# A GRU with a mixture of experts beside it: the variance's 1/sqrt with tokens on partitions, and GpSimd's long operations begun at the h of a step

## The chip, the cores and the metric

The kernel runs on one core of a Trainium2 chip. A core has TensorE (PE, matrix products), VectorE (DVE), ScalarE (ACT), GpSimd (POOL) and SyncE (SP, which issues transfers); each runs its own list of instructions in order, and they meet only through semaphores. The metric is the device time of one execution in microseconds, the median of several; less is better.

## What is computed

The reference is a chain of three parts over 16 images of 3,168 tokens with 64 channels. Cut to what matters here:

```python
h = jnp.concatenate([swin(x), txt], axis=1)              # two window-attention blocks
h = h + bigru(layernorm(h))                              # see below
h = h + moe(layernorm(h))

def bigru(x):                                            # 3168 dependent steps, both directions
    xn = layer_norm(x)
    r = sigmoid(xt_r + gh_r); z = sigmoid(xt_z + gh_z)   # gh = h @ w_hh.T + b_hh
    n = tanh(xt_n + r * gh_n); h_new = (1 - z) * n + z * h
    g = sigmoid(concat(fwd, rev) @ gate_w.T + gate_b)
    return (g * fwd + (1 - g) * rev) @ out_w.T + out_b + x

def layernorm(x): return (x - mean(x)) / sqrt(var(x) + 1e-5)
def moe(t):                                              # 8 experts, the two best of each token
    return t + sum(combine[:, e:e+1] * (gelu(t @ w1[e] + b1[e]) @ w2[e] + b2[e]) for e in range(8))
```

## The kernel before

Channels stand on partitions: 128 partitions are 64 channels of two halves (of the batch, or of the two directions of the GRU), and tokens run along the free dimension. The attention part comes first, then a short normalization pass, then the function `recur`, in which the change lies. It holds two things at once.

**The recurrence.** 3,168 steps in 198 iterations of `IT` = 16 steps. A step is a ring over three engines. ACT takes the sigmoids as tanh from PSUM (`g_rz`, line 1236). DVE runs a scan over `g_rz` in SBUF and the bank `g_G` in PSUM (`g_pre_n`, line 1356); ACT makes the tanh `g_n` (1240). DVE makes z·h twice, as float16 and as float32 (`g_zh`, 1362 and 1363), and the rounding rest (1365), then (1-z)·n in the same way (`g_zn`, 1367, 1368, 1370), and last h itself (`g_h`, 1373), whose semaphore is `h_ready`. PE adds each of these halves into the gates of the next step as it comes: 9 small matmuls from `g_zh`, 9 from `g_zn` (line 1070). A step here is counted from the start of its scan.

**The mixture**, a pipeline for everything after the GRU, works on tiles of 16 tokens of each direction and 16 images (128 x 256 values). A tile can start when both directions have reached its tokens, so it runs only in the second half of the steps: from iteration `FIRST` = 100 on, 98 iterations with steps and 4 after the last step. A table of numbers, `AT_...`, gives each piece of work of a tile its due time in steps: a piece with number `at` is done by its engine behind its part of step `at % 16`, in iteration `at // 16` after the tile's first. So in each iteration each engine does every piece once, for two to four tiles at a time, and the order on each engine is the recurrence's part of a step, then the mixture's pieces of that step. GpSimd has no part of the recurrence and is held by nothing but its inputs.

Around the change, in due steps (mod 16) of the kernel before:

- PE: the mean of squares `m_A<-m_sq,m_mean` (a 128 x 256 product, behind step 1), which leaves the variance of a token on all 64 partitions of its channels; `m_U` and `m_W` (the experts' first layer and the spread of the combine weights) behind steps 3, 7, 11, 15; `m_Y` (second layer) behind 2, 6, 10, 14; the transposes of `m_comb` (line 1197) behind 8.
- ACT: the variance out of PSUM (`m_var`, 1248, step 2), two scaled copies of it (`m_vs`, 1254 and 1257, steps 3 and 7).
- DVE: a first guess of 1/sqrt by integer arithmetic (`m_rs`, 1426, step 3).
- POOL: two Newton steps on that guess, of four operations each over 128 x 256 (lines 1533, 1535, 1537, 1539: due at steps 3 and 8), the three products of the normalization (1547, 1550, 1553: step 10), `m_dif` and `m_both` (1517, 1518, step 5, in two halves), `m_gate` and `m_mix` (1558, 1560: step 6), ranks of the experts (1489 to 1498: step 14), the chosen pair (1502 to 1511: step 2), and `m_part`, `m_comb` (1523, 1525: step 7).

Of the kernel before, what the change touches and what calls it, by code (L numbers as in the profile page):

```python
# [847 lines left out]
def recur(nc, consts, hist, wih, whh, gvec, xparts, gru_w, out_w, router, wexp, b2w, sel_c, mvec, low_c, rank_c, resid, out):  # L848
# [5 lines left out]
    with ExitStack() as ctx:  # L854
# [213 lines left out]
        def _(pe):  # L1068
# [66 lines left out]
            def mixture(i, odd, j):  # L1135
# [25 lines left out]
                if n is not None:  # L1161
# [531 lines left out]
```

## Time and profile before

| what | us |
|---|---|
| median of 3 runs | 9145.3 |
| lowest and highest | 9139.25, 9149.15 |
| the profiled execution, its own time | 9137.85 |
| span of its records | 9136.0 |
| first scan of the recurrence, from the span's start | 3491.7 |
| last scan | 9070.8 |

The profile is of one execution; the columns of its views are explained with the rows. Up to 3.49 ms the attention part and the normalization run, then the recurrence alone, from about 5.98 ms on the recurrence with the mixture beside it, and from 9.07 ms the mixture's last tiles without it. "Busy" is the time in which an engine has an instruction under way; PE's ends are modelled, so a busy PE is not PE at its peak. The granted clock is a share of 2.4 GHz: 0.50 is the lower level, 1.2 GHz.

### The profile page before, as it was taken

How to read it: one execution, taken by the hardware profiler on the slowest of the kernel's cores; microseconds unless marked ns; L12 is line 12 of the kernel's file. 1: busy time of each engine (PE TensorE's matmuls, PEld its weight loads, DVE VectorE, ACT ScalarE, POOL GpSimd, SP SyncE). 2: the span in 40 equal slices, each digit the busy share in tenths (PEclk: the TensorE clock that was granted, in tenths of full speed). 3: DMA queues.
4: the chain of work that ended last, by engine and by line, in shares of the span. 5: the costliest groups of instructions: out<-in, count | busy, mean ns of one | idle time of the engine just before them, and what ended most of it. 6: DMA issues, size and time to landing. Idle time of an engine off the chain costs nothing.

```text
span 9136.0 us, 304193 instructions
## 1 busy us (share of the span) xinstructions
PE 7585.4 (83%) x108937; PEld 4814.0 (53%) x108937; DVE 6705.7 (73%) x30668; ACT 5230.8 (57%) x15394; POOL 3130.1 (34%) x3998
## 2 busy tenths in 40 slices
PE   7888888888888546777777777789999999999998
PEld 4555554455555213444444444456666666666665
DVE  6777776777777556666666666678888888888886
ACT  6777777677777554444444444445555555555554
POOL 4555554555555100000000000034444444444444
PEclk9999999999999765555555555555555555555555
DMA  0000000000000241000000000011111111111110
GB/s 22 12 13 12 13 12 16 14 21 19 19 19 20 77 129 45 11 10 11 10 11 10 11 10 11 10 24 25 25 25 25 25 24 25 25 25 25 24 25 22
DMA packets 610239, 208.46 MB, mean 23 GB/s; under 512 B 426976, under 2 KB 609424, under 8 KB 609696
## 3 DMA queue, kind: packets, MB, share of 16 engines
q1 hardware_dynamic: 609824, 202.09, 8.9%
q8 instruction: 362, 5.93, 0.3%
q14 instruction: 53, 0.43, 0.0%
HBM read 98.30 MB, written 103.55 MB: 22 GB/s over the span
## 4 chain that ended last, share of the span: by engine, by line
PE 39%; DVE 15%; ACT 5%; issue 3%; POOL 0%; DMA 0%; SPq 0%; DVEq 0%; POOLq 0%; ACTq 0%
PE g_G L1070 28%; DVE g_pre_n L1356 5%; ACT g_rz L1236 5%; PE m_A L1137 4%; PE m_Y L1137 4%; DVE g_zh L1365 3%; DVE g_zh L1362 2%; DVE g_zn L1370 2%; DVE g_zn L1368 1%; PE m_U L1137 1%; PE m_B L1137 1%; DVE g_zh L1363 1%; DVE g_zn L1367 1%; PE m_W L1137 1%; DVE m_hm L1460 0%
## 5 line engine op out<-in xcount | busy, mean ns | idle before, releaser
L1070 PE MATMUL g_G<-g_zh,g_wz 128*128 128x16 f16 (+1 forms) x28503 | 1625.9, 184 | 716.3 <-DVE g_zh L1362 612.3
L1236 ACT ACTIVATE g_rz<-g_G 128x32 f32<-128x32 f32 x3168 | 633.2, 200 | 2681.3 <-PE g_G L1070 2675.4
L1070 PEld LDWEIGHTS g_G<-g_zh,g_wz 128*128 128x128 f16 x28503 | 1328.7, 110 | 1555.2 <-DVE g_zh L1362 1211.0
L1070 PE MATMUL g_G<-g_zn,g_wh 128*128 128x16 f16 (+1 forms) x28503 | 1587.4, 181 | 129.7 <-DVE g_zn L1370 106.4
L1356 DVE TENSOR_TENSOR_SCAN g_pre_n<-g_rz,g_G 128x32 f32<-128x32 f32 x3168 | 700.0, 221 | 1188.2 <-ACT g_rz L1236 1163.3
L1070 PEld LDWEIGHTS g_G<-g_zn,g_wh 128*128 128x128 f16 x28503 | 1187.1, 105 | 277.2 <-DVE g_zn L1370 163.0
L484 POOL TENSOR_TENSOR s<-s,mx 128x784 f32<-128x784 f32 x512 | 866.4, 1692 | 945.7 <-DVE mx L568 917.1
L1517 POOL TENSOR_TENSOR m_dif<-m_fw,m_rv 128x128 f32<-128x128 f32 x198 | 89.8, 453 | 2947.7 <-DMA m_rv<-hist 2932.0
L1238 ACT ACTIVATE g_omz<-g_rz,g_half_s 128x16 f32<-128x16 f32 x3168 | 974.6, 308 | 103.7 <-ACT g_rz L1236 0.6
L1070 PE MATMUL g_G<-g_x,g_wi 128*128 128x128 f16 x3564 | 979.9, 330 | 0.0
L491 POOL TENSOR_TENSOR pn<-ex,rc 128x784 f32<-128x784 f32 x512 | 771.5, 1507 | 467.9 <-DVE rc L576 467.9
L1365 DVE TENSOR_TENSOR g_zh<-g_zh 128x16 f16<-128x16 f32 x3168 | 797.5, 252 | 108.1
L574 DVE TENSOR_REDUCE sm<-ex 128x16 f32<-128x784 f32 x512 | 493.2, 963 | 408.6 <-ACT ex L404 408.6
L1370 DVE TENSOR_TENSOR g_zn<-g_zn 128x16 f16<-128x16 f32 x3168 | 664.7, 210 | 108.3
L1240 ACT ACTIVATE g_n<-g_pre_n 128x16 f32<-128x16 f32 x3168 | 684.6, 216 | 5.9 <-DVE g_pre_n L1356 5.9
L260 PE MATMUL T<-ident,pn 128*128 128x128 f32 x4096 | 657.0, 283 | 18.3 <-ACT pt L412 5.2
L260 PEld LDWEIGHTS T<-ident,pn 128*128 128x128 f32 x4096 | 450.9, 141 | 396.8 <-issue 325.5
L412 ACT ACTIVATE pt<-T 128x392 f32<-128x392 f32 x1024 | 516.2, 504 | 180.4 <-PE T L260 177.0
L1368 DVE TENSOR_TENSOR g_zn<-g_n,g_omz 128x16 f32<-128x16 f32 x3168 | 604.5, 191 | 0.0
L1070 PEld LDWEIGHTS g_G<-g_x,g_wi 128*128 128x128 f16 x3564 | 360.0, 117 | 433.3 <-issue 391.3
L1367 DVE TENSOR_TENSOR g_zn<-g_n,g_omz 128x16 f16<-128x16 f32 x3168 | 570.2, 180 | 0.4 <-ACT g_n L1240 0.4
L1363 DVE SCALAR_TENSOR_TENSOR g_zh<-g_rz,g_h 128x16 f32<-128x16 f32 x3168 | 555.5, 175 | 0.0
(230 smaller groups left out, 14467.3 us busy)
## 6 DMA issues: line engine op xcount, KB each, us to landing
hist<-g_h SPq DMA_DIRECT2D x396, 64.0 KB, 2.0
m_res<-resid SPq DMA_DIRECT2D x198, 64.0 KB, 1.9
m_rv<-hist SPq DMA_DIRECT2D x396, 32.0 KB, 2.0
m_fw<-hist SPq DMA_DIRECT2D x396, 32.0 KB, 2.0
out<-m_y SPq DMA_DIRECT2D x198, 64.0 KB, 1.6
tok<-xo SPq DMA_DIRECT2D x64, 196.0 KB, 2.0
b_x<-tok SPq DMA_DIRECT2D x56, 224.0 KB, 3.1
resid<-b_res SPq DMA_DIRECT2D x56, 224.0 KB, 2.0
```

Of the source, the lines that this page charges most:

```text
L260: last = nc.tensor.transpose(T[:, j * 128:(j + 1) * 128], pn[(k - AV_LAG) % R][:, at:at + 2, :].rearrange("p h k -> p (h k)"), ident[:])
L484: TT(s2[k % R][:], s1[k % R][:], mx[k % R][:].unsqueeze(2).broadcast_to([128, HW, WT]), ALU.subtract).then_inc(shifted, 1)
L491: TT(pn[i][:, :, 0:WT], ex[i][:], rc[i][:].unsqueeze(2).broadcast_to([128, HW, WT]), ALU.mult).then_inc(probs, 1)
L1070: return nc.tensor.matmul(dst, a, b, start=start, stop=True, skip_group_check=True)
L1137: return nc.tensor.matmul(dst, a, b, start=start, stop=stop, skip_group_check=True)
L1236: A(rz[:, :, :, 1], RZ[u][:, :, j, :], ACT.Tanh, scale=0.5 * unscale).then_inc(rz_ready, 1)
L1238: A(omz[:], rz[:, 1, :, 1], ACT.Identity, scale=-0.5 * HSCALE, bias=half_s[:])
L1240: A(n_[:], pre_n[:, :, 1], ACT.Tanh, scale=unscale).then_inc(n_ready, 1)
L1356: V.tensor_tensor_scan(pre_n[:].rearrange("p b e -> p (b e)"), rz[:, 0].rearrange("p b e -> p (b e)"), NX[u][:, j].rearrange("p b e -> p ( ...
L1365: V.tensor_tensor(zh2[:], zh[:], zh1[:], ALU.subtract).then_inc(zh2_ready, 1)
L1368: V.tensor_tensor(zn[:], n_[:], omz[:], ALU.mult).then_inc(zn_ready, 1)
L1370: V.tensor_tensor(zn2[:], zn[:], zn1[:], ALU.subtract).then_inc(zn2_ready, 1)
```

## The change

**The 1/sqrt is made with tokens on partitions.** The mean of squares becomes two matmuls with `m_sq` as the stationary side and two columns of `m_mean` as the moving one: the result has 128 tokens on partitions and four columns in all. `m_var`, the guess, both `m_vs` and all eight Newton operations are then 128 x 4 instead of 128 x 256, and the Newton operations stand in one run behind step 3. To bring the result back, ACT widens it to 128 x 256 (`m_wide_rs`, behind step 7), PE transposes that in two matmuls into `m_B` (`AT_RSTD`, behind step 8), and ACT copies it to SBUF as `m_rs` (`AT_KEEP_RSTD`, behind step 10).

**GpSimd's long operations are each held for the h of a step.** A new helper makes POOL wait for `h_ready` of the step that the operation is due at, and each of them has a due step of its own: ranks 15, 0, 1; `m_dif` 5 and `m_both` 6, now one operation over both halves each; `m_gate` 7 and `m_mix` 8; the normalization 11, 12, 13. The short operations have no such wait. The copy of the combine weights (`AT_CT`) goes from step 10 to 11.

```diff
-AT_DIFFER, AT_VAR, AT_GUESS, AT_NEWTON, AT_RESCALE, AT_NEWTON_2, AT_NORM = 5, 18, 19, 19, 23, 24, 26
+AT_DIFFER, AT_ADD, AT_PART, AT_BLEND = 5, 6, 7, 8
+AT_VAR, AT_GUESS, AT_NEWTON, AT_WIDEN, AT_RSTD, AT_KEEP_RSTD, AT_NORM = 18, 18, 19, 23, 24, 26, 27
...
-                    mm(A_[:, 0:TW], mean[:], sq[:]).then_inc(on["var_ready"], 1)
+                    for c in (0, 1):
+                        last = mm(A_[:, 2 * c:2 * c + 2], sq[:, 128 * c:128 * c + 128], mean[:, 0:128:C])
+                    last.then_inc(on["var_ready"], 1)
+                n = due(i, AT_RSTD, j)
+                if n is not None:
+                    pe.wait_ge(on["widened"], n + 1)
+                    pe.wait_ge(on["cen_kept"], n + 1)
+                    for c in (0, 1):
+                        last = nc.tensor.transpose(B_[:, TW + 128 * c:TW + 128 * c + 128],
+                                                   wide_rs[:, 2 * c:2 * c + 2].rearrange("p a c -> p (a c)"), ident[:])
...
-                    A(vs[0][:], var[:], ACT.Copy, scale=FIRST_NEWTON[0]).then_inc(on["var_scaled"], 1)
-                n = due(i, AT_RESCALE, j)
-                if n is not None:
-                    A(vs[1][:], var[:], ACT.Copy, scale=NEWTON[0] * HSCALE).then_inc(on["var_rescaled"], 1)
+                    A(vs[0][:], var[:], ACT.Copy, scale=FIRST_NEWTON[0])
+                    A(vs[1][:], var[:], ACT.Copy, scale=NEWTON[0] * HSCALE).then_inc(on["var_scaled"], 1)
+                n = due(i, AT_KEEP_RSTD, j)
...
+                    A(rs[:], B_[:, TW:2 * TW], ACT.Copy).then_inc(on["rstd_kept"], 1)
...
+                    A(wide_rs[:], guess[:].unsqueeze(2).broadcast_to([128, 4, C]), ACT.Copy).then_inc(on["widened"], 1)
...
+            def after(i, j):
+                if steps(i):
+                    pool.wait_ge(h_ready, i * IT + j + 1)
+
...
-                    for b in (0, 1):
-                        P.tensor_tensor(in_blocks(dif)[:, b], fw[:, b], rv[:, b, ::-1, :], ALU.subtract)
-                        last = P.tensor_tensor(in_blocks(both)[:, b], fw[:, b], rv[:, b, ::-1, :], ALU.add)
-                    last.then_inc(on["differ"], 1)
+                    after(i, j)
+                    P.tensor_tensor(in_blocks(dif), fw[:], rv[:, :, ::-1, :], ALU.subtract).then_inc(on["differ"], 1)
```

GpSimd, one iteration of the loop from behind step 2, the kernel before; the names are those of the list above, the semaphores that an operation waits for stand in brackets:

```order
L1511 TENSOR_TENSOR m_less<-m_two_l,m_lsum 128x32 [waits m_kept_sum]
L1533 TENSOR_TENSOR m_nw<-m_rs 128x256 [waits m_var_scaled,m_guessed]
...
L1539 TENSOR_TENSOR m_rs<-m_rs,m_nw 128x256 [waits m_newton]
...
L1518 TENSOR_TENSOR m_both<-m_fw,m_rv 128x128
L1558 TENSOR_TENSOR m_gate<-m_gate,m_dif 128x256 [waits m_differ,m_gated]
L1560 TENSOR_TENSOR m_mix<-m_gate,m_both 128x256 [waits m_parted]
L1523 TENSOR_TENSOR m_part<-m_share,m_chosen 128x32 [waits m_shared]
L1525 TENSOR_TENSOR m_comb<-m_part,m_chosen 128x32 [waits m_comb_part]
L1533 TENSOR_TENSOR m_nw<-m_rs 128x256 [waits m_var_rescaled]
```

and the same stretch with the change:

```order
L1577 TENSOR_TENSOR m_guess<-m_guess,m_nw 128x4 [waits m_newton]
...
L1554 TENSOR_TENSOR m_dif<-m_fw,m_rv 128x256 [waits g_h_ready]
L1513 REGISTER_ALU
L1558 TENSOR_TENSOR m_both<-m_fw,m_rv 128x256 [waits g_h_ready]
L1562 TENSOR_TENSOR m_part<-m_share,m_chosen 128x32 [waits m_shared]
L1564 TENSOR_TENSOR m_comb<-m_part,m_chosen 128x32 [waits m_comb_part]
L1513 REGISTER_ALU [waits m_differ,m_gated]
L1607 TENSOR_TENSOR m_gate<-m_gate,m_dif 128x256 [waits g_h_ready]
L1513 REGISTER_ALU [waits m_added,m_parted]
L1613 TENSOR_TENSOR m_mix<-m_gate,m_both 128x256 [waits g_h_ready]
```

The Newton run is narrow and stands whole ahead of `m_dif`; the two short operations of the combine weights now stand between `m_both` and `m_gate`; each wide operation waits for `g_h_ready`.

PE behind step 1, before (`g_zn` and `g_zh` are the recurrence, `g_x` the projection of the next steps' inputs):

```order
L1070 MATMUL g_G<-g_zn,g_wh 128x16 x2
L1137 MATMUL m_A<-m_sq,m_mean 128x256 [waits m_logits_kept,m_squared]
L1070 MATMUL g_G<-g_x,g_wi 128x2x8x8
L1123 REGISTER_ALU
L1070 MATMUL g_G<-g_zh,g_wz 128x32 [waits g_zh1_ready]
```

and now:

```order
L1072 MATMUL g_G<-g_zn,g_wh 128x16 x2
L1139 MATMUL m_A<-m_mean,m_sq 128x2 [waits m_logits_kept,m_squared]
L1139 MATMUL m_A<-m_mean,m_sq 128x2
L1072 MATMUL g_G<-g_x,g_wi 128x2x8x8
L1125 REGISTER_ALU
```

One wide product became two of two columns. PE behind step 8, before:

```order
L1070 MATMUL g_G<-g_zn,g_wh 128x16 x2
L1197 MATMUL m_B<-g_ident,m_comb 16x128 [waits m_cen_kept,m_comb_ready]
L1197 MATMUL m_B<-g_ident,m_comb 16x128
L1115 ISA
L1070 MATMUL g_G<-g_x,g_wi 128x2x8x8 [waits g_x_loaded0]
```

and now:

```order
L1072 MATMUL g_G<-g_zn,g_wh 128x16 x2
L1176 MATMUL m_B<-g_ident,m_wide_rs 128x128 [waits m_cen_kept,m_widened]
L1176 MATMUL m_B<-g_ident,m_wide_rs 128x128
L1210 MATMUL m_B<-g_ident,m_comb 16x128 [waits m_cen_kept,m_comb_ready]
L1210 MATMUL m_B<-g_ident,m_comb 16x128
```

Two transposes of full width stand ahead of the two narrow ones, and ahead of the recurrence's next work.

## Rows read from the trace of the kernel before

**Rows 1.** Busy by stretch: us, busy of each engine (x instructions), granted clock, DMA.
```profile
7000.00:8000.00 1000.00, 925.75 (x11850) 635.71 (x11850) 831.35 (x4543) 521.70 (x2018) 473.00 (x937) 0.56 0.11 25
```

**Rows 2.** Groups by line, DVE, 4000 to 5000 us: busy, mean ns, idle before.
```profile
L1356 DVE TENSOR_TENSOR_SCAN g_pre_n<-g_rz,g_G 128x32 f32<-128x32 f32 x647 | 143.0, 221 | 314.8 <-ACT g_rz L1236 314.8
...
L1365 DVE TENSOR_TENSOR g_zh<-g_zh 128x16 f16<-128x16 f32 x646 | 112.9, 175 | 22.0
```

**Rows 3.** The same groups, DVE, 7000 to 8000 us.
```profile
L1365 DVE TENSOR_TENSOR g_zh<-g_zh 128x16 f16<-128x16 f32 x505 | 164.9, 327 | 17.3
...
L1356 DVE TENSOR_TENSOR_SCAN g_pre_n<-g_rz,g_G 128x32 f32<-128x32 f32 x505 | 111.5, 221 | 128.2 <-ACT g_rz L1236 119.9
```

**Rows 4.** Timeline, all engines, step 7: start us, us, engine, line, operation.
```profile
7057.79 0.15 DVE L1362 SCALAR_TENSOR_TENSOR g_zh<-g_rz,g_h 128x16 f16<-128x16 f32 x1
...
7057.99 0.72 POOL L1560 TENSOR_TENSOR m_mix<-m_gate,m_both 128x256 f32<-128x256 f32 x1
...
7058.06 0.69 DVE L1365 TENSOR_TENSOR g_zh<-g_zh 128x16 f16<-128x16 f32 x1
```

**Rows 5.** Groups by line, POOL, 7000 to 8000 us: a narrow operation.
```profile
L1509 POOL TENSOR_TENSOR m_lsum<-m_lc 128x4 f32<-128x4 f32 x31 | 6.3, 203 | 2.4
```

**Rows 6.** Timeline, DVE, one iteration: starts of steps 0, 4, 6, 7, 8, 10.
```profile
7043.94 0.22 DVE L1356 TENSOR_TENSOR_SCAN g_pre_n<-g_rz,g_G 128x32 f32<-128x32 f32 x1 [0.16 <-ACT g_rz L1236]
...
7051.17 0.22 DVE L1356 TENSOR_TENSOR_SCAN g_pre_n<-g_rz,g_G 128x32 f32<-128x32 f32 x1 [0.43 <-ACT g_rz L1236]
...
7055.81 0.22 DVE L1356 TENSOR_TENSOR_SCAN g_pre_n<-g_rz,g_G 128x32 f32<-128x32 f32 x1 [0.16 <-ACT g_rz L1236]
...
7057.65 0.22 DVE L1356 TENSOR_TENSOR_SCAN g_pre_n<-g_rz,g_G 128x32 f32<-128x32 f32 x1 [0.45 <-ACT g_rz L1236]
...
7059.76 0.22 DVE L1356 TENSOR_TENSOR_SCAN g_pre_n<-g_rz,g_G 128x32 f32<-128x32 f32 x1 [0.43 <-ACT g_rz L1236]
...
7064.09 0.22 DVE L1356 TENSOR_TENSOR_SCAN g_pre_n<-g_rz,g_G 128x32 f32<-128x32 f32 x1 [0.16 <-ACT g_rz L1236]
```

**Rows 7.** Timeline, DVE: h of step 10, then starts of steps 12, 13, 15.
```profile
7064.98 0.17 DVE L1373 SCALAR_TENSOR_TENSOR g_h<-g_zh,g_zn 128x16 f32<-128x16 f32 x1
...
7067.45 0.22 DVE L1356 TENSOR_TENSOR_SCAN g_pre_n<-g_rz,g_G 128x32 f32<-128x32 f32 x1 [0.24 <-ACT g_rz L1236]
...
7069.56 0.22 DVE L1356 TENSOR_TENSOR_SCAN g_pre_n<-g_rz,g_G 128x32 f32<-128x32 f32 x1
...
7072.84 0.22 DVE L1356 TENSOR_TENSOR_SCAN g_pre_n<-g_rz,g_G 128x32 f32<-128x32 f32 x1
...
7075.63 0.22 DVE L1356 TENSOR_TENSOR_SCAN g_pre_n<-g_rz,g_G 128x32 f32<-128x32 f32 x1 [0.16 <-ACT g_rz L1236]
```

**Rows 8.** Timeline, all engines: the ranks' start behind step 14.
```profile
7072.38 0.42 DVE L1430 TENSOR_TENSOR m_beat<-m_lg 128x256 f32<-128x256 f32 x1
...
7072.88 0.73 POOL L1489 TENSOR_TENSOR m_beat<-m_beat,m_low 128x256 f32<-128x256 f32 x1 [3.27 <-DVE m_beat L1430]
```

**Rows 9.** Timeline, PE: `g_zh` groups of steps 3, 6, 7, 8, 12, 15; mean; transposes.
```profile
7047.36 1.22 PE L1137 MATMUL m_A<-m_sq,m_mean 128*128 128x256 f32 x2
...
7050.22 0.43 PE L1070 MATMUL g_G<-g_zh,g_wz 128*128 128x32 f16 x9
...
7056.62 0.52 PE L1070 MATMUL g_G<-g_zh,g_wz 128*128 128x32 f16 x9
...
7058.68 0.52 PE L1070 MATMUL g_G<-g_zh,g_wz 128*128 128x32 f16 x9
...
7061.03 0.41 PE L1070 MATMUL g_G<-g_zh,g_wz 128*128 128x32 f16 x9
...
7061.61 0.58 PE L1197 MATMUL m_B<-g_ident,m_comb 128*16 128x128 f32 x2
...
7068.38 0.44 PE L1070 MATMUL g_G<-g_zh,g_wz 128*128 128x32 f16 x9
...
7073.88 0.43 PE L1070 MATMUL g_G<-g_zh,g_wz 128*128 128x32 f16 x6
```

More of the change, by code:

```diff
@@ L895, in recur @@
         eps, newton = mb("eps", [128, 1]), mb("newton", [128, 2])
-        vs = [mb(f"vs{k}", [128, 2 * IT * HB]) for k in (0, 1)]
+        var, nw, guess, *vs = (mb(k, [128, 4]) for k in ("var", "nw", "guess", "vs0", "vs1"))
+        wide_rs = mb("wide_rs", [128, 4, C])
         b1 = mb("b1", [128, NP])
         fw, rv, res = mb("fw", [128, 2, IT, HB]), mb("rv", [128, 2, IT, HB]), mb("res", [128, 2, IT * HB])
-        gate, dif, both, mix, sq, cen, var, rs, nw = (mb(k, [128, 2 * IT * HB]) for k in ("gate", "dif", "both", "mix", "sq", "cen", "var", "rs", "nw"))
+        gate, dif, both, mix, sq, cen, rs = (mb(k, [128, 2 * IT * HB]) for k in ("gate", "dif", "both", "mix", "sq", "cen", "rs"))
         xn, base, h2 = ([mb(f"{k}{u}", [128, 2 * IT * HB]) for u in (0, 1)] for k in ("xn", "base", "h2"))
@@ L1274, in mixture @@
                     A(cen[:], B_[:, 0:TW], ACT.Copy).then_inc(on["cen_kept"], 1)
+                n = due(i, AT_WIDEN, j)
+                if n is not None:
+                    act.wait_ge(on["newton"], n * 8 + 8)
+                    if not (isinstance(n, int) and n == 0):
+                        act.wait_ge(on["rstd_ready"], n)
+                    A(wide_rs[:], guess[:].unsqueeze(2).broadcast_to([128, 4, C]), ACT.Copy).then_inc(on["widened"], 1)
                 n = due(i, AT_CT, j)
@@ L1515, in mixture @@
                     pool.wait_ge(loaded, (n + 1) * 160)
-                    for b in (0, 1):
-                        P.tensor_tensor(in_blocks(dif)[:, b], fw[:, b], rv[:, b, ::-1, :], ALU.subtract)
-                        last = P.tensor_tensor(in_blocks(both)[:, b], fw[:, b], rv[:, b, ::-1, :], ALU.add)
-                    last.then_inc(on["differ"], 1)
+                    after(i, j)
+                    P.tensor_tensor(in_blocks(dif), fw[:], rv[:, :, ::-1, :], ALU.subtract).then_inc(on["differ"], 1)
+                n = due(i, AT_ADD, j)
+                if n is not None:
+                    after(i, j)
+                    P.tensor_tensor(in_blocks(both), fw[:], rv[:, :, ::-1, :], ALU.add).then_inc(on["added"], 1)
                 n = due(i, AT_COMB, j)
@@ L1557, in mixture @@
                     pool.wait_ge(on["differ"], n + 1)
+                    after(i, j)
                     P.tensor_tensor(gate[:], gate[:], dif[:], ALU.mult).then_inc(on["parted"], 1)
+                n = due(i, AT_BLEND, j)
+                if n is not None:
                     pool.wait_ge(on["parted"], n + 1)
+                    pool.wait_ge(on["added"], n + 1)
+                    after(i, j)
                     P.tensor_tensor(mix[:], gate[:], both[:], ALU.add).then_inc(on["blended"], 1)
```

51 lines of the change are left out of this document (36 added, 15 removed).

## The prediction

> **What bounds the kernel now.** I read the busy time by stretch first, then the groups by line in two stretches, then the timeline of one iteration. The change touches only the part in which recurrence and mixture run together: 98 iterations of 16 steps. The recurrence alone makes 647 scans in 1000 us, 1.546 us a step [rows 2]; with the mixture it makes 505, 1.98 us a step, 31.7 us an iteration [rows 3]. The floor of 16 steps is 24.7 us, so the mixture adds 7.0 us to each iteration and 98 x 7.0 = 686 us in all. That is what there is to win. POOL is busy 473 of 1000 us and PE 926 [rows 1].
>
> The 7.0 us have two causes. The first: DVE's small operations take longer. The rounding rest of z·h lasts 175 ns alone and 327 ns beside the mixture, 152 ns more in the mean of all steps [rows 2, 3]. The timeline shows why: in step 7 it starts at 7058.06 and lasts 0.69 us, while POOL's `m_mix` runs from 7057.99 to 7058.71; less its own 0.175, it ran from 7058.58 on, 0.13 us ahead of POOL's end [rows 4]. The scan, with one input in SBUF and one in PSUM, takes 221 ns in both stretches [rows 2, 3]. So a wide POOL operation holds up the DVE operations that read two tensors in SBUF, for nearly its length. The second cause is PE: behind most steps it does a block of the mixture before it comes to the recurrence's next matmuls, and where that block is long the next scan is late. Steps without wide POOL operations show it undisturbed: steps 0 to 3 take 7.23 us [rows 6], step 6 1.84 [rows 6], steps 10 and 11 3.36 [rows 6, 7], 13 and 14 3.28 [rows 7]. These nine take 15.71 us where alone they would take 13.91. The other seven take 31.69 - 15.71 = 15.98 us where alone they would take 10.82: 5.2 us too much. That is the part the change aims at, but PE's blocks stand in those steps too, hidden under the longer DVE.
>
> **The Newton operations.** Eight of 128 x 256 become eight of 128 x 4. The nearest row is `m_lsum`, 203 ns for four columns [rows 5]; a wide one takes about 0.73 [rows 8]. They run behind step 3 and into step 5, 8 x (0.20 + 0.08) = 2.2 us in place of two runs of about 3. Each holds DVE for the few elements that it moves, so I count nothing; the bound above is 8 x 0.05 = 0.4 us an iteration.
>
> **The held operations.** POOL starts 0.08 us behind the DVE operation that it waited for: `m_beat` of DVE ends at 7072.80, POOL's starts at 7072.88 [rows 8]. So a wide one starts at the end of h + 0.08, lasts 0.73 and sets DVE free 0.13 before its end: h + 0.68. The end of h is 0.89 + 0.17 = 1.06 us into a step [rows 6, 7], the next scan comes at 1.546 at the earliest, and the first two-input operation 0.14 behind it [rows 4, 6]: h + 0.63. The stall falls from up to a whole operation to 0.05 us, and to nothing wherever PE makes the next scan late. Of the ten such places only that of the ranks' 128-column operation behind step 1, with two shorter ones that follow it at once, has no such cover: they reach into step 2, and I leave that step as it is, 1.7 us. I count 0.05 us of stall an iteration, between 0 and 10 x 0.1. What waits behind the held operations on POOL is only the next one, and their readers on PE stand steps later. One meeting is new: `m_both` behind step 6 beside DVE's own long two-input `m_base`. DVE's begins first, so POOL waits some 0.3 us, and step 6 has 0.29 us of cover; at worst 0.1.
>
> **What is late next: PE.** With the stalls gone, a step is as long as PE's work in it. In an undisturbed step the next scan comes a fixed time behind the first `g_zh` matmul: 0.95 us in step 3 (7050.22 to 7051.17), 1.03 in step 6, which has two projections (7056.62 to 7057.65) [rows 6, 9]. PE reaches `g_zh` at its own time in the disturbed steps too. Step 7: 7058.68 is 1.03 into the step, with two projections 2.06. Step 15: 7073.88 is 1.04 in, 2.07. Step 8: 7061.03 is 1.27 in, 2.22. Step 12: 7068.38 is 0.93 in, 1.88 [rows 6, 7, 9]. Step 4 has the same PE work as 12, 1.88. Step 5 has one wide product behind it, like 13, which with 14 takes 3.28 [rows 7]; 1.69, a little over the half. Step 9 follows the two new transposes. The two old ones take 0.58 us with 16 stationary columns; the mean's product took 1.22, and steps behind such a product last 1.6 to 1.7 [rows 9]. The four together lie near 1.2; I take 1.65 for step 9, between 1.55 and 1.9. Sum of the seven: 1.88 + 1.69 + 2.06 + 2.22 + 1.65 + 1.88 + 2.07 = 13.45 us, against 15.98. The mean itself shrinks from 1.22 us to two matmuls of two columns; since step 2 may be held by the ranks I take 0.05 us for it, between 0 and 0.15. ACT's new copies (0.4 us, like its old ones) lie in the half of each step in which it has nothing to do.
>
> **The sum.** 15.98 - 13.45 + 0.05 - 0.05 = 2.53 us an iteration at the granted clock as it stands.
>
> **The clock.** The mean is 0.56 here [rows 1], so PE has 2.4 GHz for (0.56 - 0.50)/0.50 = 12% of the time, 3.8 us of an iteration, and 1.2 GHz otherwise. Before, much of that fell on steps held by DVE and was worth nothing there. Now steps 3 to 8 and 10 to 13 wait for PE throughout: in 29 us there are 29.1 - 24.7 = 4.4 us of waiting for PE, 0.15 us per us in the mean, and 0.28 in steps 7 and 8, where they are densest. The same 3.8 us at 2.4 GHz would give back 0.6 to 1.05 us. I take 0.7, near the mean, between 0 and twice the better figure, 2.1. The Trainium skill (TensorE: Matmul & The Clock Gate, Part 1) says that the gate opens when the array has lately been busy; by that rule the denser iteration gets more of it, and the gain moves to the upper end. No row here shows an iteration that dense.
>
> Gain: 2.53 + 0.70 = 3.23 us x 98 = 317 us. The last tiles behind the recurrence lose some Newton time and gain a longer way for the 1/sqrt; I count zero, between -5 and +5 us. The profiled execution took 9137.85 us, 7.45 under the median, so 9137.85 - 317 = 8821, and on the median's footing 8828; I write 8829.
>
> **Rivals.**
> (a) *Forecast*: stalls gone, PE the bound, clock share about as now. 8829; own range 8770 to 8890. Chance 0.55.
> (b) *The clock opens wide*: PE is so dense that 2.4 GHz is granted twice as long or more; 2.53 + 1.8 to 2.1 us, x 98, 8690 to 8720, centre 8705. For it: PE is 93% busy already. Against: once it is faster it is idle more. 0.17.
> (c) *The cover is thinner than counted*: transposes at their upper bound (+0.25), narrow operations cost DVE 0.4, no gain from the clock: 2.53 - 0.65 = 1.9 us x 98, 8960; with half of it 8900. 0.20.
> (d) *The holding changes nothing*: POOL's wide operations stretch DVE wherever they are, and only the eight Newton ones are saved, roughly half of the stalls, but of it PE takes back half: 1.2 us x 98, about 9025. 0.04.
> (e) *Slower*: POOL does not start at h + 0.08 but late, because the wait on a counted value costs it a register operation each time. Its operation then reaches deep into the next step at ten places. At a delay d the stall is d + 0.05 less the cover, the waiting for PE behind those ten steps, 3.4 us in all (0.7 behind steps 0 and 8, none behind 1); the stalls come to 3.1 us and cancel the gain at d near 0.6 us. At 0.8 us they make 5.1 us, the iteration is 1.9 us longer than before: 9330. Against it: the register operation can be done ahead of the wait. 0.03. The last 0.01 is for no change.
>
> **Range and chances.** 8710 to 8925 holds (a), the near half of (b) and about half of (c): about 0.8. A difference of under 0.2% (18 us) can't be told from none here. Faster 0.96, within it 0.01, slower 0.03.
>
> **What would show it.** The rounding rest of z·h back near 175 ns in the mean, from 327; POOL's wide operations starting 0.08 us behind an h; 560 or so scans in 1000 us in place of 505; steps 7, 8 and 15 near 2.1 us each and ended by PE. I am wrong if steps 4, 7, 8, 12, 15 fall well under the lengths above (then the clock did more, and the granted share is well over 0.56), or if zh or zn operations stay long (then the stall lies elsewhere), or if PE waits for `m_wide_rs` behind step 8.

## The result, and the profile after

The changed kernel takes 8707.3 us (median of 4 runs, 8705.3 to 8712.2), the kernel before 9145.3 (4 runs, 9139.3 to 9149.2): a ratio of 0.9522, 95% interval 0.9506 to 0.9539. The forecast was 8829 with a range from 8710 to 8925: the direction is right, and the time lies 122 us under the forecast and just below the range. The profiled executions took 9137.9 and 8705.3 us, a difference of 432.6 where 317 was forecast.

Busy time by stretch, the kernel after, 7000 to 8000 us (columns as in [rows 1]):
```profile
7000.00:8000.00 1000.00, 987.98 (x13916) 692.21 (x13915) 784.66 (x5272) 598.58 (x2417) 407.76 (x1032) 0.71 0.12 29
```
Against [rows 1] PE is busy 988 us in 1000 in place of 926, POOL 408 in place of 473, and the granted clock is 0.71 in place of 0.56.

Groups by line, the kernel after, DVE, the same stretch (they answer to [rows 3]):
```profile
L1380 DVE TENSOR_TENSOR_SCAN g_pre_n<-g_rz,g_G 128x32 f32<-128x32 f32 x586 | 129.3, 221 | 167.0 <-ACT g_rz L1249 147.2
L1394 DVE TENSOR_TENSOR g_zn<-g_zn 128x16 f16<-128x16 f32 x586 | 102.5, 175 | 20.0
L1389 DVE TENSOR_TENSOR g_zh<-g_zh 128x16 f16<-128x16 f32 x585 | 102.3, 175 | 20.0
```
The rounding rest of z·h is back from 327 ns to the 175 that it takes alone [rows 2, 3]. There are 586 scans in place of 505: 27.3 us an iteration in place of 31.7.

Groups by line and shape, the kernel after, POOL, the same stretch: a wide operation and a narrow one of the Newton steps:
```profile
L1554 POOL TENSOR_TENSOR m_dif<-m_fw,m_rv 128x256 f32<-128x256 f32 x37 | 26.7, 722 | 41.7 <-DVE g_h L1397 41.7
...
L1571 POOL TENSOR_TENSOR m_nw<-m_guess 128x4 f32<-128x4 f32 x74 | 15.5, 209 | 2.9
```
All idle time ahead of `m_dif` now ends with DVE's h, as the change wants, and the narrow operation takes 209 ns (203 for the like one of [rows 5]). The timeline of step 5 shows the two beside each other (start, duration, engine, line):
```profile
7340.10 0.17 DVE L1397 SCALAR_TENSOR_TENSOR g_h<-g_zh,g_zn 128x16 f32<-128x16 f32 x1
7340.19 0.41 DVE L1484 TENSOR_TENSOR m_hm<-m_hg,m_W 128x256 f32<-128x256 f32 x1
7340.35 0.72 POOL L1554 TENSOR_TENSOR m_dif<-m_fw,m_rv 128x256 f32<-128x256 f32 x1 [1.11 <-DVE g_h L1397]
7340.84 0.22 DVE L1380 TENSOR_TENSOR_SCAN g_pre_n<-g_rz,g_G 128x32 f32<-128x32 f32 x1 [0.24 <-ACT g_rz L1249]
7340.98 0.15 DVE L1386 SCALAR_TENSOR_TENSOR g_zh<-g_rz,g_h 128x16 f16<-128x16 f32 x1
```
h ends at 7340.27, POOL starts 0.08 later and sets DVE free at about 7340.95, and the first two-input operation of the next step, at 7340.98, is not held up.

Now the steps of one iteration: the scans on DVE, whose distance is the length of a step:
```profile
7330.18 0.22 DVE L1380 TENSOR_TENSOR_SCAN g_pre_n<-g_rz,g_G 128x32 f32<-128x32 f32 x1 [0.65 <-ACT g_rz L1249]
...
7339.21 0.22 DVE L1380 TENSOR_TENSOR_SCAN g_pre_n<-g_rz,g_G 128x32 f32<-128x32 f32 x1 [0.33 <-ACT g_rz L1249]
...
7342.68 0.22 DVE L1380 TENSOR_TENSOR_SCAN g_pre_n<-g_rz,g_G 128x32 f32<-128x32 f32 x1 [0.45 <-ACT g_rz L1249]
7344.72 0.22 DVE L1380 TENSOR_TENSOR_SCAN g_pre_n<-g_rz,g_G 128x32 f32<-128x32 f32 x1 [0.98 <-ACT g_rz L1249]
7346.25 0.22 DVE L1380 TENSOR_TENSOR_SCAN g_pre_n<-g_rz,g_G 128x32 f32<-128x32 f32 x1
...
7355.67 0.22 DVE L1380 TENSOR_TENSOR_SCAN g_pre_n<-g_rz,g_G 128x32 f32<-128x32 f32 x1
7357.73 0.22 DVE L1380 TENSOR_TENSOR_SCAN g_pre_n<-g_rz,g_G 128x32 f32<-128x32 f32 x1 [0.65 <-ACT g_rz L1249]
```
The rows are the starts of steps 0, 5, 7, 8, 9, 15 and of the next step 0. Busy time by stretch, the same iteration cut where the granted clock changes:
```profile
7330.18:7343.99 13.81, 13.81 (x178) 9.72 (x175) 10.32 (x71) 8.18 (x33) 6.86 (x23) 0.50 0.12 29
7344.10:7354.20 10.10, 9.85 (x161) 6.93 (x159) 8.54 (x55) 6.41 (x26) 3.17 (x5) 1.00 0.16 37
7354.30:7357.73 3.43, 3.43 (x49) 2.29 (x48) 2.61 (x20) 1.70 (x9) 0.81 (x2) 0.50 0.01 2
```
Up to 7343.99, in step 7, PE has 1.2 GHz (0.50) and no idle time at all; then 2.4 GHz (1.00) through steps 8 to 13; then 1.2 again. Step 7 takes 2.04 us and step 15 2.06, as forecast (2.06, 2.07). Step 8 takes 1.53 where 2.22 was forecast, and steps 8 to 14 together 10.95 us (7344.72 to 7355.67). In the forecast they had 2.22 + 1.65 + 3.36 + 1.88 + 3.28 = 12.39.

### The profile page after: what moved, and what is told of

Read it like the earlier page. It is cut to its first block, busy times and chain, and to the rows that moved or that the text cites. A ratio compares the mean times of both kernels' runs of the same rounds, so it can differ in the third digit from the quotient of the medians.

```text
span 8703.5 us, 306365 instructions
## 1 busy us (share of the span) xinstructions
PE 7363.5 (85%) x109333; PEld 4696.4 (54%) x109333; DVE 6226.3 (72%) x30668; ACT 5207.4 (60%) x15592; POOL 2730.0 (31%) x3800
## 4 chain that ended last, share of the span: by engine, by line
PE 46%; DVE 7%; ACT 4%; issue 2%; DMA 0%; POOL 0%; SPq 0%; DVEq 0%; ACTq 0%; POOLq 0%
PE g_G L1072 33%; DVE g_pre_n L1380 5%; PE m_Y L1139 5%; PE m_A L1139 4%; ACT g_rz L1249 4%; PE m_U L1139 3%; DVE g_zh L1386 2%; PE m_W L1139 1%; DVE m_hm L1484 0%; ACT m_hg L1312 0%; DVE g_zh L1389 0%; DVE g_zh L1387 0%; PE m_B L1139 0%; DMA g_ident<-consts 0%; DMA m_rv<-hist 0%
## 5 line engine op out<-in xcount | busy, mean ns | idle before, releaser
L1072 PEld LDWEIGHTS g_G<-g_zh,g_wz 128*128 128x128 f16 x28503 | 1271.2, 107 | 1471.5 <-DVE g_zh L1386 1273.4
L1554 POOL TENSOR_TENSOR m_dif<-m_fw,m_rv 128x256 f32<-128x256 f32 x99 | 71.5, 722 | 3047.1 <-DVE g_h L1397 3047.0
L1072 PE MATMUL g_G<-g_x,g_wi 128*128 128x128 f16 x3564 | 932.4, 315 | 0.0
L1394 DVE TENSOR_TENSOR g_zn<-g_zn 128x16 f16<-128x16 f32 x3168 | 554.9, 175 | 108.0
L1389 DVE TENSOR_TENSOR g_zh<-g_zh 128x16 f16<-128x16 f32 x3168 | 554.4, 175 | 108.1
L1397 DVE SCALAR_TENSOR_TENSOR g_h<-g_zh,g_zn 128x16 f32<-128x16 f32 x3168 | 534.9, 169 | 0.0
```

The lines of the kernel that those rows point to most:

```text
L1072: return nc.tensor.matmul(dst, a, b, start=start, stop=True, skip_group_check=True)
L1389: V.tensor_tensor(zh2[:], zh[:], zh1[:], ALU.subtract).then_inc(zh2_ready, 1)
L1394: V.tensor_tensor(zn2[:], zn[:], zn1[:], ALU.subtract).then_inc(zn2_ready, 1)
```

## The experiments

The theory after the result: the change does two things at once. It takes away DVE's stalls (the 2.53 us of the prediction, called the cold sum here, as it is counted at the clock as it stood), and because no stall then leaves PE idle, the clock is at 2.4 GHz for long and shortens the steps that wait for PE. Rivals: the cold sum alone was too small; or the gain is that of two parts which add up. An iteration's length below is the time from the first scan of iteration 100 to the last scan, over their number, times 16; a step's length is a median over the last 87 iterations.

**Each part alone.** `narrow_only` keeps the narrow variance and gives up the holding:
```diff
             def after(i, j):
-                if steps(i):
-                    pool.wait_ge(h_ready, i * IT + j + 1)
+                pass
```


> The changed kernel without the wait for h: GpSimd's wide operations start as soon as their inputs are there, the 1/sqrt is narrow. Forecast's theory (the stall depends on when a wide operation runs; PE is the bound behind it): the Newton stalls of steps 4, 5 and 8 are gone, those of m_mix, the normalization and above all the ranks in step 15 stay; about 1.0 to 1.5 us of the 4.4 us an iteration that the change brought, 9000 us, between 8950 and 9050. Clock theory (2.4 GHz comes where PE is dense and stays while it is): the granted clock of the shared part lies between 0.56 and 0.71, and the gains of this kernel and of hold_only add up to clearly less than 438 us. Rival (fixed costs, each part worth its own): the two gains add up to 438 us.

`hold_only` is the kernel before with the holding and the new places of the wide operations, the Newton operations wide and not held:
```diff
+                n = due(i, AT_ADD, j)
+                if n is not None:
+                    after(i, j)
+                    P.tensor_tensor(in_blocks(both), fw[:], rv[:, :, ::-1, :], ALU.add).then_inc(on["added"], 1)
...
+                    after(i, j)
```


> The kernel before with GpSimd's long operations held for the h of a step and one due step each, but the Newton operations eight wide ones as before, not held. Forecast's theory: the stalls of the ranks (step 15), of m_mix and of the normalization are gone, those of the eight Newton operations in steps 4, 5, 8 and 9 stay, some 2 us of the 5.2; about 1.2 to 1.8 us an iteration are won, 9000 us, between 8940 and 9050. Clock theory: the granted clock of the shared part stays near 0.6. Rival (each part is worth its own): with narrow_only it adds up to 438 us; if the holding does nothing, 9145.

Measured: `narrow_only` 9040.7 us (9033.4 to 9048.0), ratio 0.9893 (0.9876 to 0.9909); `hold_only` 9037.8 (9035.6 to 9039.3), ratio 0.9888 (0.9871 to 0.9904). Busy time by stretch, `narrow_only`, then `hold_only`:
```profile
7000.00:8000.00 1000.00, 940.70 (x12429) 671.50 (x12425) 801.36 (x4709) 537.40 (x2157) 358.32 (x909) 0.58 0.11 26
```
```profile
7000.00:8000.00 1000.00, 933.45 (x12330) 651.24 (x12331) 784.90 (x4729) 542.37 (x2098) 486.36 (x916) 0.58 0.11 26
```
The gains, 99 and 101 us, make 200, and both together give 432 to 438. In both the clock is at 0.58. The rest isn't clock alone: stalls are left, and some have grown. In `narrow_only` step 5 takes 2.52 us, step 12 2.39 and step 15 2.78, where the kernel before has 2.28, 2.11 and 2.79; in `hold_only` step 4 takes 2.33, step 8 2.88 and step 9 2.09, where it has 2.35, 2.26 and 2.00. That POOL, with less to do in one step, starts earlier in another and there in the middle of the recurrence would explain the longer ones; it is not shown. The clock falls at these stalls: in step 12 of `narrow_only` in 68 of 87 iterations, in step 9 of `hold_only` in 78, while in the changed kernel it stays at 2.4 GHz from step 7 to step 13 or 14, and in 17 iterations into step 2 of the next.

**Where in the step the long operation starts.** `hold_at_zh` holds POOL as the change does, but for DVE's first operation of a step in place of its last:
```diff
-                    pool.wait_ge(h_ready, i * IT + j + 1)
+                    pool.wait_ge(zh1_ready, i * IT + j + 1)
```


> The changed kernel with GpSimd's wide operations held not for h but for the first product of z and h (g_zh, 0.29 us into a step): the same waits in number and order, at another place in the step. Theory (a wide operation stalls two-input DVE operations wherever it overlaps them): it now begins in the middle of DVE's chain and stalls the rounding rest by about 0.5 us in steps 15, 0, 5, 6, 7, 8, 11, 12, 13 and by 0.25 in step 1; PE covers some of it at 1.2 GHz, but the clock opens less. 29 to 30.5 us an iteration, 8880 to 9040. Rival (the gain came from spreading the operations over the steps and narrowing them, not from their place in the step): 8707.

Measured: 9030.7 us (9028.3 to 9031.9), ratio 0.9888 (0.9871 to 0.9904), 30.5 us an iteration. Busy time by stretch:
```profile
7000.00:8000.00 1000.00, 959.90 (x12435) 684.65 (x12432) 836.39 (x4718) 539.57 (x2162) 360.03 (x920) 0.56 0.11 26
```
Its timeline, step 5, DVE and POOL:
```profile
7506.65 0.76 POOL L1554 TENSOR_TENSOR m_dif<-m_fw,m_rv 128x256 f32<-128x256 f32 x1 [0.24 <-DVE g_zh L1386]
...
7506.73 0.71 DVE L1392 TENSOR_TENSOR g_zn<-g_n,g_omz 128x16 f32<-128x16 f32 x1
7507.48 0.18 DVE L1394 TENSOR_TENSOR g_zn<-g_zn 128x16 f16<-128x16 f32 x1
7507.57 0.17 DVE L1397 SCALAR_TENSOR_TENSOR g_h<-g_zh,g_zn 128x16 f32<-128x16 f32 x1
```
`m_dif`, begun 0.52 us behind the scan of 7506.13 and not 1.14 as above, stretches DVE's 0.17 us operation to 0.71, and step 5 to 2.08 us from 1.63. Steps 1, 5, 6, 11, 12 and 13 are longer than they are undisturbed at 1.2 GHz (lengths below), by 0.12 to 0.45 us each and by some 1.8 us together, of the 3.2 us by which the iteration is longer than the changed kernel's. The rest is the clock's: with the same work on PE it is 0.56 in place of 0.71. The number of waits is the same in both kernels: it is the place that pays. PE is busy 960 of 1000 us here and only 926 in the kernel before [rows 1], and both have 0.56, so PE's busy time alone does not set the clock.

**The clock, by more and by less work on PE.** `mean_extra` puts the old wide product of the mean ahead of the narrow ones in step 1, its result overwritten; `gate_less` leaves both float32 products of the gate out and puts one f16 product of 256 columns and two of one column in their place (its gate values mean nothing):
```diff
+                    mm(A_[:, 0:TW], mean[:], sq[:])
                     for c in (0, 1):
                         last = mm(A_[:, 2 * c:2 * c + 2], sq[:, 128 * c:128 * c + 128], mean[:, 0:128:C])
```


> The changed kernel with the old wide product of the mean of squares kept ahead of the two narrow ones; its result is overwritten. PE has about 0.9 us more to do at 1.2 GHz behind step 1, ahead of step 2, whose length of 1.69 us is set by the ranks on GpSimd. Clock theory: steps 2 to 4 are dense, 2.4 GHz comes earlier or more often, the granted clock of the shared part rises over 0.71 and the time is the same or less, 8640 to 8710. Rival (the clock has nothing to do with what PE does): step 2 gets 0.05 to 0.1 us longer, 8712 to 8720, clock 0.71.

```diff
-                    mm(A_[:, 0:TW], gf[:], wide(fw[:]), stop=False)
+                    mm(A_[:, 0:TW], wh1[:, 0, :], flat(wh2[:])[:, 0:256], stop=False)
...
-                        last = mm(A_[:, b * 128:b * 128 + 128], gr[:], rv[:, b, ::-1, :], start=False)
+                        last = mm(A_[:, b * 128:b * 128 + 1], gr[:], rv[:, b, 0, 0:1])
```


> The changed kernel with both float32 products of the gate left out: one 256-column float16 product and two of one column stand in their place (the gate's values are meaningless; nothing else changes). PE has some 1.5 us less to do behind steps 4 and 5. Rival (less work is less time): steps 5 and 6 go from 1.63 and 1.84 to 1.55, 0.37 us an iteration, 8671. Clock theory: PE is no longer dense ahead of step 7, 2.4 GHz comes later (behind steps 10 and 11), steps 8 to 11 are as long as at 1.2 GHz, and the time is equal or greater in spite of the work left out: 8710 to 8800, clock under 0.71.

Measured: `mean_extra` 8721.3 us (8716.2 to 8728.9), ratio 0.9544 (0.9528 to 0.9560); `gate_less` 8719.8 (8714.9 to 8725.3), ratio 0.9541 (0.9525 to 0.9557). Busy time by stretch, `mean_extra`, then `gate_less`:
```profile
7000.00:8000.00 1000.00, 990.80 (x13989) 704.09 (x13987) 791.31 (x5275) 600.44 (x2416) 405.93 (x1017) 0.75 0.12 29
```
```profile
7000.00:8000.00 1000.00, 983.08 (x13877) 677.63 (x13874) 794.08 (x5278) 602.78 (x2417) 409.43 (x1021) 0.69 0.12 29
```
In `mean_extra` step 2 is 0.60 us longer (2.29 for 1.69), not 0.05 to 0.1. The ranks on POOL do set the 1.69 (where they do not fall into step 2, in `narrow_only` and `hold_at_zh`, it takes 1.55), but PE has little to spare beside them. In the changed kernel, around step 2, whose scan is at 7060.83:
```profile
7060.49 0.93 PEld L1139 LDWEIGHTS m_A<-m_mean,m_sq 128*128 128x128 f32 x4
7060.50 1.01 PE L1139 MATMUL m_A<-m_mean,m_sq 128*128 128x2 f32 x4
...
7061.43 0.43 PE L1072 MATMUL g_G<-g_zh,g_wz 128*128 128x32 f16 x9
```
The two products of two columns are four instructions with a load of 128 columns each, and take 1.01 us, little less than the 1.22 of the wide one [rows 9]. In the changed kernel PE comes to `g_zh` 0.93 us behind the start of the mean's products. `mean_extra`, where the scan of this step 2 is at 7096.94, has both forms in a row:
```profile
7096.52 1.20 PE L1139 MATMUL m_A<-m_sq,m_mean 128*128 128x256 f32 x2
7097.52 0.85 PE L1139 MATMUL m_A<-m_mean,m_sq 128*128 128x2 f32 x4
...
7098.29 0.43 PE L1072 MATMUL g_G<-g_zh,g_wz 128*128 128x32 f16 x9
```
It comes there after 1.77 us, 0.84 later, and the step is 0.60 longer. In return the clock opens in step 6 in place of 7, and the iteration is as long as before it, 27.3 us. In `gate_less` steps 5 and 6 are 0.08 and 0.19 us shorter, the clock opens in step 8, and the iteration is again 27.3 us. Neither ratio can be told from the changed kernel's. What was taken from PE's work at 1.2 GHz was lost again by a later opening, and what was added was won back by an earlier one. Three kernels with different work at 27.3 us is an observation; what fixes that length stays open.

**More work on PE that serves nothing.** If the clock is what limits, products behind the work of thinly filled steps must make the kernel faster. `fill_a` adds eleven of 256 columns an iteration, `fill_b` eighteen (`FILL = {0: 4, 1: 5, 2: 1, 8: 2, 13: 4, 14: 2}`):
```diff
+FILL = {0: 3, 1: 4, 8: 1, 13: 3}
...
+            def fill(count):
+                for _ in range(count):
+                    mm(Y[:, 256:512], wh1[:, 0, :], flat(wh2[:])[:, 0:256], start=True)
...
                         mixture(i, odd, j)
+                        fill(FILL.get(j, 0))
```


> The changed kernel with 11 more matmuls in each shared iteration (128 x 256 float16 on constants, into 256 columns of m_Y's bank that nobody reads): 3 behind step 0, 4 behind step 1, 1 behind step 8, 3 behind step 13, that is where PE has least to do. Each takes 0.21 us at 1.2 GHz. Clock theory (2.4 GHz, once granted, stays as long as PE is used enough): the stretch at 2.4 GHz that ended in step 14 now goes on, steps 15 to 6 shrink to 1.53 to 1.6 us like steps 8 to 13, the iteration is about 25 us in place of 27.3, granted clock of the shared part over 0.9, time 8480 to 8530. Rival (the clock follows something else, a power or time budget): the added work lengthens the cold steps, about 11 x 0.1 us an iteration, 8760 to 8820, clock 0.71 or less.

> The same with 18 such matmuls: 4 behind step 0, 5 behind 1, 1 behind 2, 2 behind 8, 4 behind 13, 2 behind step 13 to 14 more. Clock theory: as fill_a if that kept 2.4 GHz throughout, with a little added where PE's work at 2.4 GHz no longer fits (0 to 0.3 us an iteration); if fill_a did not keep it, this one does: 8480 to 8560. Rival: 18 x 0.1 us more an iteration than the changed kernel, 8830 to 8890.

Measured: `fill_a` 8599.0 us (8588.6 to 8607.8), ratio 0.9417 (0.9401 to 0.9433), clock 0.93; `fill_b` 8641.3 (8622.8 to 8650.0), ratio 0.9454 (0.9439 to 0.9470), clock 0.94. By the ratios `fill_a` is some 96 us under the changed kernel (0.9522 - 0.9417, of 9145), and that comes from added work; seven more products cost more than they keep. Both spoil the output: a start flag on columns 256 to 511 spoils the sums being made in columns 0 to 255 of the same bank (below). `fill_c` to `fill_f` add to the bank in place of starting it anew, and leave nothing of the computation out:
```diff
+                for k in range(count):
+                    nc.tensor.matmul(Y[:, 256:512], wh1[:, 0, :], flat(wh2[:])[:, 0:256], start=first and k == 0,
+                                     stop=True, skip_group_check=True)
```


> The changed kernel with eleven products of 256 columns per iteration added on TensorE behind the work of steps 0 (three), 1 (four), 8 (one) and 13 (three), as in fill_a, but adding to the unused half of their bank instead of starting it anew, so that they leave the sums in the bank's other half alone. Nothing is left out; the products serve nothing. My theory (what the time follows is the clock, and the kind of write costs nothing): as fill_a, 8600 us (8575 to 8630), 25.9 to 26.1 us per iteration, a granted clock of 0.90 to 0.97 in the stretch with all three parts. Rival (fill_a's gain came from wrong data, not from the clock): 8700 us or more at a clock near 0.75.

> As fill_c, with fourteen products in place of eleven: steps 0 (four), 1 (four), 2 (one), 8 (one) and 13 (four). My theory: the few iterations in which fill_c may still fall to 1.2 GHz are gone; 8590 us (8560 to 8630), clock 0.94 to 1.0. Rival (at full clock the extra products are themselves on the path, since a step of 1.53 us leaves TensorE little time): 8640 to 8680 us.

> As fill_c, with one more product of 256 columns behind the work of step 3: steps 0 (three), 1 (four), 3 (one), 8 (one), 13 (three). In fill_c the clock still fell in step 2 in 34 of 87 iterations and stayed at 1.2 GHz for up to four steps. My theory (that fall follows the thin step 3): 8570 to 8600 us at a clock above 0.93. Rival (a product more costs about what it keeps): 8605 to 8640 us.

> As fill_e, with one product moved from step 1 to step 2: steps 0 (three), 1 (three), 2 (one), 3 (one), 8 (one), 13 (three). In fill_c step 1 at 2.4 GHz took 1.69 us where the shortest steps take 1.53, so its four products lie on the path by 0.15 us. My theory: 8555 to 8600 us at a clock above 0.93. Rival (step 2, 1.68 us at 2.4 GHz as it is, grows by as much as step 1 shrinks): 8600 to 8640 us.

| kernel | products in steps | us, median (range) | ratio (95%) | us an iteration |
|---|---|---|---|---|
| changed kernel | none | 8707.3 (8705.3 to 8712.2) | 0.9522 (0.9506 to 0.9539) | 27.3 |
| fill_c | 0: 3, 1: 4, 8: 1, 13: 3 | 8611.6 (8601.9 to 8616.8) | 0.9412 (0.9396 to 0.9428) | 26.2 |
| fill_d | 0: 4, 1: 4, 2: 1, 8: 1, 13: 4 | 8632.3 (8619.2 to 8643.1) | 0.9433 (0.9417 to 0.9449) | 26.4 |
| fill_e | fill_c's, and 3: 1 | 8601.8 (8597.2 to 8608.7) | 0.9421 (0.9406 to 0.9437) | 26.1 |
| fill_f | fill_e's, one of step 1 in step 2 | 8609.8 (8606.8 to 8616.4) | 0.9428 (0.9413 to 0.9444) | 26.3 |

Busy time by stretch, `fill_c`, the whole stretch and then 35 us of it:
```profile
7000.00:8000.00 1000.00, 993.88 (x15055) 704.82 (x15051) 841.14 (x5545) 623.81 (x2541) 430.01 (x1085) 0.93 0.13 30
```
```profile
7301.00:7336.00 35.00, 34.69 (x535) 24.32 (x532) 30.49 (x198) 22.19 (x90) 14.07 (x33) 1.00 0.14 33
```
The clock goes from 0.71 to 0.93 and, as the second line shows, stays at 2.4 GHz for more than an iteration at a time. All four are faster than both kernels; between `fill_c`, `fill_e` and `fill_f` the ratios don't tell. `fill_d`'s three products more were a loss against `fill_c`, measured beside it, and the gain that I expected of the one in step 3 is not shown. The times expected of `narrow_only`, `hold_only`, `hold_at_zh`, `gate_less` and `fill_c` held; `mean_extra`, `fill_a`, `fill_b`, `fill_d`, `fill_e` and `fill_f` all took longer than I expected, by 2 to 81 us beyond the upper bounds.

**The same products in the kernel before.** `fill_before` is the kernel before with `fill_c`'s eleven products:
```diff
+FILL = {0: 3, 1: 4, 8: 1, 13: 3}
...
                         mixture(i, odd, j)
+                    if fills and j != 14:
+                        fill(FILL.get(j, 0), j == 0 and isinstance(i, int) and i == FIRST)
```


> The kernel before with fill_c's eleven products per iteration and nothing else of the change: it tells the clock's part from the stalls'. My theory: two causes, of which this takes away one. Its nine undisturbed steps fall to 1.53 to 1.6 us, the seven disturbed ones keep what VectorE waits for GpSimd, some 5 us over 7 times 1.55; together 29.5 to 30.5 us per iteration, 8940 to 9030 us, if the clock opens in it (0.8 to 0.95); if the idle time of the disturbed steps keeps it shut, 9120 to 9200 us at a clock under 0.65. Rival (the clock was all, and the order of GpSimd's work only a way to it): 8600 to 8750 us.

Measured: 9165.0 us (9143.0 to 9185.6, 10 runs), ratio 1.0012 (1.0003 to 1.0022), if anything slower: the 96 us that these products bring in the changed kernel are not there. Busy time by stretch, `fill_before`: the whole, then steps 0 to 3 of one iteration, steps 0 to 4 of another with the start of step 5, and step 4 of it alone:
```profile
7000.00:8000.00 1000.00, 924.98 (x12081) 648.51 (x12080) 811.04 (x4493) 513.54 (x2000) 471.99 (x939) 0.63 0.10 25
```
```profile
7633.10:7641.40 8.30, 8.30 (x104) 5.39 (x100) 5.12 (x37) 4.30 (x17) 1.75 (x8) 0.50 0.16 42
7665.78:7675.60 9.82, 8.76 (x144) 6.25 (x138) 8.40 (x51) 6.07 (x23) 4.88 (x13) 1.00 0.17 39
7671.93:7674.44 2.51, 1.72 (x27) 1.16 (x23) 2.30 (x10) 1.09 (x5) 2.27 (x4) 1.00 0.16 35
```
The second iteration's scans on DVE, starts of steps 0, 4 and 5, and a Newton operation of POOL in step 4:
```profile
7665.78 0.22 DVE L1367 TENSOR_TENSOR_SCAN g_pre_n<-g_rz,g_G 128x32 f32<-128x32 f32 x1 [0.16 <-ACT g_rz L1247]
...
7671.93 0.22 DVE L1367 TENSOR_TENSOR_SCAN g_pre_n<-g_rz,g_G 128x32 f32<-128x32 f32 x1 [0.27 <-ACT g_rz L1247]
7674.44 0.22 DVE L1367 TENSOR_TENSOR_SCAN g_pre_n<-g_rz,g_G 128x32 f32<-128x32 f32 x1
```
```profile
7672.43 0.72 POOL L1546 TENSOR_TENSOR m_nw<-m_nw,m_vs 128x256 f32<-128x256 f32 x1
```
Steps 0 to 3 take 8.30 us at 1.2 GHz and 6.15 at 2.4 (7665.78 to 7671.93). Step 4, which DVE and POOL's Newton operations hold, takes 2.51 at 2.4 GHz, no less than the 2.37 that it takes in the kernel before at 1.2 GHz (median of 55). In it PE is idle for 0.79 of 2.51 us, and in 72 of 87 iterations the clock falls in the step after it. So a stall does harm twice: the clock gives nothing back in that step, and it falls behind it. The 9165 us are a balance, though. In 43 of 87 iterations steps 0 to 3 run at 2.4 GHz throughout and take 6.15 us, where the kernel before takes 7.16; the other 44 begin at 1.2 GHz, where the added products lie on the path, and take 8.3. What the one half wins the other loses. My theory had 8940 to 9030 here if the clock opened, 9120 to 9200 if it stayed under 0.65, and it is the second case.

## Why the prediction was wrong, and where it was right

**What bounded the kernel** was read rightly. The stalls of DVE's two-input operations are gone with POOL's starts at h (175 ns for 327), and `hold_at_zh` shows that the start's place in the step is what counts. PE is the bound after it, with no idle time at 1.2 GHz in the iteration shown.

**The cold sum** was small by 0.25 us an iteration. Each step's length at 1.2 GHz without a stall can be had from one kernel or another (medians over those of the last 87 iterations in which the step lay wholly at 1.2 GHz; for step 7 of the changed kernel that is a single one). Steps 0 to 7 and 15 of the changed kernel take 2.19, 1.55, 1.69, 1.74, 1.87, 1.63, 1.84, 2.06 and 2.06; steps 8 and 9 of `hold_at_zh` 2.19 and 1.55; steps 10 to 14 of `hold_only` 1.63, 1.74, 1.87, 1.63 and 1.65. They make 28.9 us. The forecast had 15.71 + 13.45 = 29.16. Steps 4, 7, 8, 12 and 15 are within 0.03 us of it; step 9 was 0.10 too long, step 5 0.06, and steps 0 to 3 together 0.06. Against the before's 31.65 (27.30 + 4.35, below) 2.78 us are gained at 1.2 GHz where I counted 2.53. The kernel before may stand for 1.2 GHz there: the medians of its own steps at 1.2 GHz add up to 31.5, so the 12% of the time that it had at 2.4 GHz gave back nothing that shows.

**The clock** is the step that failed. I took 0.70 us, "near the mean, between 0 and twice the better figure, 2.1". Of the profiled difference of 432.6 us, 4.4 lie behind the last scan (65.2 us then, 60.8 now) and 1.7 ahead of the first; the rest over 98 is 4.35 us an iteration. Less the 2.78 that is 1.57 from the clock: 0.87 over my term, 85 of the 116 us missing. The cold sum's 0.25 make 25 more, and the ends 6.

Where the reasoning broke: I held the time at 2.4 GHz to be a given 3.8 us an iteration and asked only what it would buy. What I thought it would buy was about right: with the share at (0.71 - 0.50)/0.50 = 42% it is 11.5 us an iteration, and the 1.57 us are 0.14 per us, where the prediction had 0.15 in the mean. The share was wrong, because the change itself alters it, from 12% to 42%, as PE goes from 926 to 988 us busy in 1000. That the stalls were what kept it low `hold_at_zh` shows, which has the same work on PE, some 1.8 us of stalls an iteration, and 0.56. What exactly sets the share stays open: `hold_at_zh` is busy 960 us, `narrow_only` 941 and `fill_before` 925, and they have 0.56, 0.58 and 0.63, so where the idle time and the work fall counts too. The trace of before had a hint in its stretch without the mixture, where PE idles more and the clock is at 0.50 throughout (against 926 and 0.56 in [rows 1]):
```profile
4000.00:5000.00 1000.00, 754.39 (x12443) 498.42 (x12441) 641.20 (x5172) 433.01 (x1941) 0.00 (x0) 0.50 0.06 11
```
The Trainium skill (TensorE: Matmul & The Clock Gate, Part 1) says that the clock follows how busy the array has lately been. I quoted it and gave it the upper end only; the trace of the changed kernel agrees with it (0.71 with PE busy 988 us), and so does `fill_c` (0.93 with 994).

**The rivals.** (b), the clock opens wide, at 8705 with a chance of 0.17, is what came: 2.4 GHz was granted for 11.5 us an iteration in place of 3.8. That it lies 2 us from the measured time is in part luck. It had "2.53 + 1.8 to 2.1", and the runs show 2.78 + 1.57: its clock term was too big, the cold sum too small, and the two errors nearly cancel. My argument against it, that a faster PE is idle more, is true but small: 9.85 busy of 10.10 us at 2.4 GHz. (c), cover (the waiting for PE that hides a stall) thinner than counted, fell: step 9 behind the transposes took 1.55 and not 1.9. The mean's narrow form gave nothing of its 0.05 us: step 2 takes 1.69 us in `hold_only` too, which has the wide one. (d) fell with 175 ns. (e) fell with the 0.08 us between h and POOL.

**The stall that I counted,** 0.05 us, isn't seen at 1.2 GHz, where the waiting for PE hides it. At 2.4 GHz it does not, and there it is. The kernel after, POOL and DVE around the scan of step 9:
```profile
7345.86 0.72 POOL L1613 TENSOR_TENSOR m_mix<-m_gate,m_both 128x256 f32<-128x256 f32 x1 [1.25 <-DVE g_h L1397]
...
7346.25 0.22 DVE L1380 TENSOR_TENSOR_SCAN g_pre_n<-g_rz,g_G 128x32 f32<-128x32 f32 x1
...
7346.39 0.22 DVE L1386 SCALAR_TENSOR_TENSOR g_zh<-g_rz,g_h 128x16 f16<-128x16 f32 x1
```
The first two-input operation takes 0.22 us, not 0.15, and the step 1.60, not 1.53; so do steps 12 and 13. That is the margin of h + 0.68 against h + 0.63 which the prediction worked out, and it costs some 0.2 us an iteration.

**Why the parts don't add up.** The two halves alone gain 99 and 101 us because each leaves about 2 us of stalls standing, in steps 5, 12 and 15 or in 4, 8 and 9, some of them longer than before, and with them the clock stays near 0.58. Only when the stalls of both are gone does the clock's gain come on top.

## What to carry to other kernels

When a change takes away the idle time of a PE that is nearly always busy, don't carry the granted clock over from the trace of before: work out the time with the old share and with a wide one, and widen the range to both, since here the clock gave 1.6 of 4.4 us. Where GpSimd and VectorE share the work of a chain, ask of each long GpSimd operation at what point of the step it starts, and judge the edits together, as each alone was worth under half of its share. Where TensorE falls back to 1.2 GHz between dense stretches, a few products without use in its thin steps are worth a trial, but only after the stalls are gone: with the stalls there, `fill_before` won nothing.

## What the runs showed of the hardware that was not expected

- **Work without use made the kernel faster.** Eleven products of 256 columns an iteration took some 100 us off the changed kernel (`fill_c`: 96 by the medians, 101 by the ratios), as the clock went from 0.71 to 0.93.
- **More or less work at 1.2 GHz left the iteration at 27.3 us** in `mean_extra` and `gate_less`, by an earlier or a later opening of the clock. These kernels' medians lie 12 and 14 us above the changed one's, with intervals of the ratios that overlap.
- **A start flag reaches over the whole width of a bank.** With it on columns 256 to 511 while sums were being made in columns 0 to 255, the output was off by a relative 0.16 (`fill_a`); without it (`fill_c`) the sums are left alone. The Trainium skill (PSUM — Partial Sum Buffer, The four PSUM rules) says so of two accumulation groups open in one bank, and these two runs agree.
- **Two products of two columns took hardly less than one of 256**: 1.01 us at 1.2 GHz, with 0.93 us of weight loads beside them, and the wide one 1.22 [rows 9].
- **The clock fell without any long idle time of PE.** From 7000 to 8000 us PE is never idle for more than 0.54 us at a time in the kernel before, and never more than 0.30 in the changed one, and both fall back to 1.2 GHz about once an iteration.
- **POOL sets DVE free ahead of its own end**: in `hold_at_zh` `m_dif` runs to 7507.41, and DVE's held operation ends at 7507.44; if it then took its usual 0.17 us, it ran from 7507.27 on, 0.14 us before POOL's end.
